# The row maximum of the grouped attention in two f32r parts made from PSUM, in place of three bf16 parts

### What does this kernel compute?

```python
q = (x @ Wq).reshape(b, T, 32, 16); k = (x @ Wk).reshape(b, T, 8, 16); v = (x @ Wv).reshape(b, T, 8, 16)
q, k = _apply_rope(q), _apply_rope(k)
scores = jnp.einsum('bkgtd,bksd->bkgts', qg, k) / sqrt(16)
scores = jnp.where(causal, scores, -inf)
attn = jax.nn.softmax(scores, axis=-1)
ctx = jnp.einsum('bkgts,bksd->bkgtd', attn, v)
x = _layernorm(x + ctx @ Wo + b_out)
```

### What does the change do?

`split_max` makes two parts of type f32r in two steps. The first negates the turned maximum out of PSUM and rounds it to f32r; the second computes, again out of PSUM, the negated maximum less the first part. The second step reads the bank of `sc_ps` too, so `scores_t` waits for both. Two transfers carry float32 words in place of three that carry bf16. `m_row` has one buffer in place of two, and `send_max(b)` waits for the readers of batch `b - 1`. The ones are f32r, and the matmuls of `add_max` have two rows in each row group.

```diff
-        ones_bf = sb(f"{tag}_ones_bf", [P, P], BF16)
+        ones_r = sb(f"{tag}_ones_r", [P, P], F32R)
...
-        m_neg = sb(f"{tag}_m_neg", [KV * I, P])
-        m_rest = sb(f"{tag}_m_rest", [KV * I, P])
-        m_parts = sb(f"{tag}_m_parts", [KV * I, 3, P], BF16)
-        m_row = sb(f"{tag}_m_row", [P, 2, 2, N], BF16)
+        m_parts = sb(f"{tag}_m_parts", [KV * I, 2, P], F32R)
+        m_row = sb(f"{tag}_m_row", [P, 2, N], F32R)
...
                 def send_max(b):
-                    sp.wait_ge(m_step, 5 * (b + 1))
-                    if b >= 2:
-                        sp.wait_ge(st_full, 8 * (b - 1))
-                    for p in range(3):
-                        sp.dma_start(m_row[p:P:32, b % 2, :, :].rearrange("j h t -> j (h t)"), m_parts[:, p, :]
-                                     ).then_inc(m_ld, 16)
+                    sp.wait_ge(m_step, 2 * (b + 1))
+                    if b > 0:
+                        sp.wait_ge(st_full, 8 * b)
+                    for p in range(2):
+                        sp.dma_start(m_row[p:P:32, :, :].rearrange("j h t -> j (h t)").bitcast(F32),
+                                     m_parts[:, p, :].bitcast(F32)).then_inc(m_ld, 16)
...
                         elif j == 0:
-                            pe.wait_ge(m_step, 5 * b + 1)
+                            pe.wait_ge(m_step, 2 * (b + 1))
...
                 def add_max(b, half):
                     if half == 0:
-                        pe.wait_ge(m_ld, 48 * (b + 1))
+                        pe.wait_ge(m_ld, 32 * (b + 1))
                     for j in range(4):
-                        nc.tensor.matmul(sc_ps[:, j, :], ones_bf[32 * j:32 * j + 3, :],
-                                         m_row[32 * j:32 * j + 3, b % 2, half, :],
+                        nc.tensor.matmul(sc_ps[:, j, :], ones_r[32 * j:32 * j + 2, :],
+                                         m_row[32 * j:32 * j + 2, half, :],
                                          start=False, stop=True, skip_group_check=True).then_inc(st_full, 1)
...
-                nc.vector.memset(ones_bf[:, :], 1.0).then_inc(set_done, 1)
+                nc.vector.memset(ones_r[:, :].bitcast(F32), 1.0).then_inc(set_done, 1)
...
                 def split_max(b):
                     dve.wait_ge(mT_full, b + 1)
                     if b > 0:
-                        dve.wait_ge(m_ld, 48 * b)
-                    nc.vector.tensor_scalar(m_neg[:, :], sc_ps[0:KV * I, 0, 0:P], -1.0, None, ALU.mult).then_inc(m_step, 1)
-                    dve.wait_ge(m_step, b * 5 + 1)
-                    nc.vector.tensor_copy(m_parts[:, 0, :], m_neg[:, :]).then_inc(m_step, 1)
-                    dve.wait_ge(m_step, b * 5 + 2)
-                    nc.vector.tensor_tensor(m_rest[:, :], m_neg[:, :], m_parts[:, 0, :], ALU.subtract).then_inc(m_step, 1)
-                    dve.wait_ge(m_step, b * 5 + 3)
-                    nc.vector.tensor_copy(m_parts[:, 1, :], m_rest[:, :]).then_inc(m_step, 1)
-                    dve.wait_ge(m_step, b * 5 + 4)
-                    nc.vector.tensor_tensor(m_parts[:, 2, :], m_rest[:, :], m_parts[:, 1, :], ALU.subtract
-                                            ).then_inc(m_step, 1)
+                        dve.wait_ge(m_ld, 32 * b)
+                    turned = sc_ps[0:KV * I, 0, 0:P]
+                    nc.vector.tensor_scalar(m_parts[:, 0, :], turned, -1.0, None, ALU.mult).then_inc(m_step, 1)
+                    dve.wait_ge(m_step, b * 2 + 1)
+                    nc.vector.scalar_tensor_tensor(out=m_parts[:, 1, :], in0=turned, scalar=-1.0, in1=m_parts[:, 0, :],
+                                                   op0=ALU.mult, op1=ALU.subtract).then_inc(m_step, 1)
```

### What did one profiled run look like?

One profiled execution on the slowest core, in us unless ns is written; L12 is line 12 of the kernel. 1 busy time (PEld: TensorE's weight loads), 2 busy tenths in 40 slices (PEclk: granted clock), 3 DMA queues, 4 the chain that ended last, 5 costly groups with the idle time before them and its releaser, 6 DMA issues. The chain is left out here.

```text
span 3456.8 us, 57813 instructions
## 1 busy us (share of the span) xinstructions
PE 3040.2 (88%) x21948; PEld 1766.5 (51%) x21948; DVE 2114.3 (61%) x2636; ACT 1531.2 (44%) x2642; POOL 938.5 (27%) x1397
## 2 busy tenths in 40 slices
PE   7999968999669968999996999599999995889997
PEld 4444323333256646888885676222222223767785
DVE  4555658999335443444444344699999992562167
ACT  3222324777533213333331333179999994321132
POOL 3444451333200001111120245423333331001154
PEclk9999986999879988999998999789999997899998
DMA  3222335555231005455443122323333323339976
GB/s 114 67 73 75 87 96 130 155 157 146 77 107 33 9 26 146 126 160 154 127 152 99 54 89 76 117 72 94 97 99 100 93 81 102 90 113 364 401 244 181
DMA packets 370294, 413.27 MB, mean 120 GB/s; under 512 B 62737, under 2 KB 246673, under 8 KB 368786
## 3 DMA queue, kind: packets, MB, share of 16 engines
q1 hardware_dynamic: 211552, 251.69, 23.6%
q10 hardware_dynamic: 135938, 100.69, 9.5%
q0 software_dynamic: 22528, 57.19, 5.5%
HBM read 299.88 MB, written 108.92 MB: 118 GB/s over the span
## 5 line engine op out<-in xcount | busy, mean ns | idle before, releaser
L394 ACT ACTIVATE c_probs<-c_st 128x512 f32<-128x512 f32 x1536 | 834.7, 597 | 214.9 <-PE c_st L320 202.6
L433 DVE TENSOR_REDUCE c_maxes<-c_s 128x2 f32<-128x1024 f32 x768 | 898.7, 1211 | 27.6 <-PE c_s L301 26.2
L337 PE MATMUL c_o<-c_probs,c_v_aug 128*32 128x256 f32 x6144 | 496.9, 395 | 46.8 <-ACT c_o_raw L404 28.9
L301 PE MATMUL c_s<-c_k_st,c_q_st 48*128 48x512 bf16 (+1 forms) x1536 | 344.8, 446 | 67.8 <-DMA c_k_st<-c_k_dram 40.1
L320 PE MATMUL c_st<-c_q_st,c_k_st 51*128 51x512 bf16 (+1 forms) x1536 | 319.6, 394 | 5.3 <-DVE c_y L459 5.1
L301 PEld LDWEIGHTS c_s<-c_k_st,c_q_st 48*128 48x128 bf16 (+1 forms) x1536 | 100.9, 128 | 401.8 <-issue 226.7
L337 PEld LDWEIGHTS c_o<-c_probs,c_v_aug 128*32 128x32 f32 x6144 | 124.4, 108 | 317.7 <-issue 214.3
L2961 DVE TENSOR_TENSOR f_w_lo<-f_w_raw,f_w_hi 128x1536 fp32r<-128x1536 f32 x64 | 116.8, 1825 | 108.7 <-ACT f_w_hi L2882 108.6
L320 PEld LDWEIGHTS c_st<-c_q_st,c_k_st 51*128 51x128 bf16 (+1 forms) x1536 | 144.0, 127 | 53.7 <-issue 23.0
L2882 ACT ACTIVATE f_w_hi<-f_w_raw 128x1536 fp32r<-128x1536 f32 x64 | 95.3, 1488 | 92.7 <-PE f_out_ps L2832 58.8
L3028 POOL CAST f_parts<-f_ctx 128x512 bf16<-128x512 f32 x16 | 12.4, 775 | 444.7 <-DMA f_ctx<-in_ctx 444.7
(11 more groups left out here) (419 smaller groups left out, 6017.7 us busy)
## 6 DMA issues: line engine op xcount, KB each, us to landing
f_w_raw<-in_f_win ACTq DMA_DIRECT2D x96, 256.0 KB, 3.1
f_w_raw<-in_f_wup ACTq DMA_DIRECT2D x96, 256.0 KB, 3.4
f_w_raw<-in_f_wdown ACTq DMA_DIRECT2D x96, 256.0 KB, 3.7
c_o_dram<-c_o_raw SPq DMA_DIRECT2D x64, 256.0 KB, 2.5
f_x<-x_dram SPq DMA_DIRECT2D x48, 256.0 KB, 4.3
c_k_dram<-f_parts ACTq DMA_DIRECT2D x96, 128.0 KB, 2.7
c_q_dram<-a_parts SPq DMA_DIRECT2D x96, 128.0 KB, 2.4
c_q_st<-c_q_dram SPq DMA_DIRECT2D x128, 96.0 KB, 2.2
```

Of the source, the lines that this page charges most:

```text
L301: mm = nc.tensor.matmul(s1_ps[:, i, half, :], q_st[r:r + ROWS, s, i, tt * P:(tt + 1) * P], k_st[r:r + ROWS, s, i, :], start=True, stop=True)
L337: mm = nc.tensor.matmul(o_ps[32 * h:32 * h + 32, queries], v_aug[:, (j // NG) % NBS, st, head_of(j, h), :], probs[:, (st * 4 + i * 2 + hal ...
L394: nc.scalar.activation(probs[:, e % 8, :], st_ps[:, st_bank(j, e), :], ACT.Exp).then_inc(exp_done, 1)
L433: nc.vector.tensor_reduce(maxes[:, j % 2, :].rearrange("p (h r) -> p h r", h=2)[:, :, i * KT + tt], s1_ps[:, i, :, :], AX.X, ALU.max).then ...
```

### How long did it take before?

| | us |
|---|---|
| median of 3 runs | 3454.83 |
| lowest, highest | 3448.98, 3464.68 |
| profiled execution | 3458.54 |
| its span, first to last instruction | 3456.8 |
| TensorE busy (share of the span) | 3040.2 (88%) |
| VectorE busy | 2114.3 (61%) |
| ScalarE busy | 1531.2 (44%) |
| GpSimd busy | 938.5 (27%) |

### Faster or slower?

Faster: a run takes 0.66% less time than it did.

The changed kernel takes 3434.1 us in the median of 11 runs (3428.8 to 3449.3), the kernel before 3458.3 us (3449.0 to 3469.8, 11 runs beside them). The ratio is 0.9934 with a 95% interval of 0.9916 to 0.9952: 24 us or 0.66% faster. The profiled execution took 3428.8 us with a span of 3427.0 us.

A forecast was written before the change was run, and what follows sets the result against it. TensorE was taken to bound the attention stage, with waits rooted in VectorE's four late split steps. Terms -12.9 - 9.3 + 4.7 + 2.0 - 9.0 = -24.5 us gave 3434.0, or 3430.3 from the median; middle 3432, range 3422 to 3445.

The forecast's parts named there:

- Step 1: VectorE's split of the maximum: two PSUM steps of 0.28 us replace five, ending at T+0.90, not T+4.3 (T: maximum's turn).
- Step 2: Before the transposed scores TensorE waits for both split steps: +0.31 us in 15 passes, +4.7 us.
- Step 3: Two transfers land before TensorE adds the maximum, with 2.7 us to spare; the 12.9 us wait goes.
- Step 4: VectorE's normalizing product is ready before the output projection, with 1.5 us cover; the 9.3 us wait goes.
- Step 5: Matmuls adding the maximum cost 2 us more in f32r, mostly an exposed weight load in each pass's first group.
- Step 6: TensorE's clock stays up in the stage once both gaps are gone: -9.0 us, the least certain term.
- forecast of 81.0 us for the three passes: Sign in the changed profile: three attention passes that took 83.47 us at full clock would take about 81.0.
- clock rival: TensorE's half-clock stretches stay or reappear elsewhere: only -15.5 us, 3439 to 3443; 20%.
- GpSimd rival: VectorE's second split step waits for GpSimd or is long: +7 us, 3438 to 3441; 7%.
- rivals of serialized f32r: Matmuls adding the maximum: row groups run one after another, +22 us, 5%; or split in two passes and serialized, +97 us, 4%.
- late parts: The transferred parts still reach TensorE late, so the 12.9 us wait stays: 3447 us; 2%.
- wait of ScalarE: Sign of being wrong: TensorE's wait for ScalarE's exponentials before the second half of the scores grows instead; no size given.

The follow-up runs named there:

- the parts late: Changed kernel, but SyncE sends the parts of the maximum only after VectorE's following reciprocal; 3441.8 us, ratio 0.9939.
- the product late: Changed kernel with an added VectorE reciprocal behind the split that nothing reads, the parts sent as early as before; 3466.8 us, ratio 1.0016.

### Why was the prediction right?

The forecast was 3432.0 us from a sum of -24.5; measured are 3434.1 and -24.1. That the two differences agree this closely is partly luck. The interval of the ratio allows 17 to 29 us, the stage lost 26.25 us in the first pair of profiles and 29.8 in the second, and the untouched stages moved by some us as well. The terms are better tested one by one:

- *Step 1, the split.* Two steps of 0.28 us, ending at T+0.90, as worked out. That a PSUM input spares VectorE the wait for GpSimd was read from neighbours; the bf16 split from PSUM shows it, with both kinds of step beside one GpSimd operation in 12 passes.
- *Step 2, TensorE waits for both steps.* It starts at T+0.96 as said. 4.7 us were forecast for 15 passes; with one step less the stage, which holds 14 of these waits, is 4.4 us shorter, the same 0.31 us each.
- *Step 3, the transfers.* No wait, at T+5.99 to the hundredth. Of the 2.7 us to spare some 2.5 were there: 0.6 us more of queue costs nothing, 3.3 us more costs 0.8 us per pass.
- *Step 4, normalizing.* No wait. With 3.3 us more work on VectorE the wait is back and costs 1.73 us per pass, so 1.6 us were to spare, where 1.5 were worked out.
- *Step 5, f32r.* 2.0 us forecast for the stage, 1.84 measured, and all but 0.01 us per pass of it in the first group, as argued. The four row groups do run side by side.
- *Step 6, the clock.* -9.0 us, and the profile shows the clock at 1.00. This term was the least certain. Half-clock stretches inside passes 1 to 14 stand in both profiles of the kernel before and in all three kernels into which waits were put back, and in none of the nine other profiles. One of these nine kernels, the one with two f32r parts through SBUF, had waits too, of up to 1.0 us before the projection in 11 passes, and kept its clock there. So waits don't always bring the clock down. What the term is worth in a single execution varies: in the second profile of the kernel before the stage was 3.5 us longer still. That the gaps alone bring it down, I call supported, not shown. Either gap went with such stretches without the other, in one profile each (3.4 us with the parts late, 10.2 us with the product late); how large a gap it takes isn't settled.
- *Mis-sized.* Waits and clock of the first profile give 24.5 us for the stage, and it lost 26.25. The difference, some 0.13 us in each of 14 passes, is in the two waits. Their rows count from the modelled end of the matmul before. Measured from start to start the wait for the parts was 7.30 - 5.68 = 1.62 us and not 1.56, and from L1575 to L1607 there lay 1.07 us, against 0.32 in the bf16 kernels without that wait: 0.75 and not 0.67. (The changed kernel has 0.43 there, as f32r adds 0.1.) The forecast of 81.0 us for the three passes was therefore too high; they take 80.55.
- *Rivals.* The clock rival (3439 to 3443) fell by the clock row, the GpSimd rival by L1833's 278 to 279 ns in 16 passes, in 12 of which GpSimd was at work, the rivals of serialized f32r by the start of L1605 0.43 us after L1573, and the late parts by the wait list. No wait of ScalarE took their place.

The rule of the Trainium skill on VectorE's fixed cost for a PSUM source ("VectorE: DVE Perf Modes", errata section), weighed in step 1, isn't borne out for steps of this size with two inputs: 278 ns with a PSUM and an SBUF input, 280 with two SBUF inputs. For one input it stays open: the copy out of SBUF takes 214 to 216 ns where GpSimd is idle, and the negation out of PSUM 268 to 279, a difference near the 65 ns estimated in step 1, but they are different operations. The Trainium skill's "GPSIMD Engine Reference", in the table of its section "Specifications", names contention for the SBUF interfaces with VectorE instructions "in a 2-port perf mode or with two SBUF inputs"; the runs agree for the subtraction, which has two SBUF inputs (279 to 1311 ns). The copy, with one, waited as well (214 to 1266 ns); whether it ran in such a mode no run here shows.

### What carries over to other kernels?

A tiny VectorE step that reads only SBUF can cost a whole GpSimd operation if it starts beside one, here up to 1.3 us in place of 0.2 to 0.3. If its input still lies in PSUM, it can be worth reading it from there twice in place of staging it. Where an intermediate result blocks a bank that the critical engine wants to overwrite, every step that reads it there is paid in full (0.31 us a pass here); another bank that happened to be free took most of that price away. And a shift inside a softmax needs no exact value, so ask how many parts it really needs before making them faster.

### What did the runs show that I had not expected?

A third of the stage's gain in the first pair of profiles, 9.0 of 26.25 us, is the clock. It was forecast, as the least certain term; what surprises is how little idle time went with it. The engine was idle for only 2.6 us out of 31 in the passes concerned: 7.8 us of idle time in three passes went with 7.6 us of slower work. And the idle times that the rows give for TensorE were too small by 0.06 and 0.08 us where the matmul ahead overlaps, which adds up to some 1.8 us over the stage.
